# Order of the normalization groups between two passes over an adjacency matrix, and of the second group of the last layer

**Profiler page.** One profiled execution on the slowest core, in us unless ns is written; L12 is line 12 of the kernel. 1 busy time (PEld: TensorE's weight loads), 2 busy tenths in 40 slices (PEclk: granted clock), 3 DMA queues, 4 the chain that ended last, 5 costly groups with the idle time before them and its releaser, 6 DMA issues.

```text
span 1098.6 us, 42005 instructions
## 1 busy us (share of the span) xinstructions
PE 1053.3 (96%) x16560; PEld 683.0 (62%) x16560; DVE 887.3 (81%) x1495; ACT 652.4 (59%) x1614; POOL 60.4 (5%) x137
## 2 busy tenths in 40 slices
PE   7889999999999978999999999999989999999996
PEld 6566666666666655656666666666556565655654
DVE  5998999999999975567887878787788667667675
ACT  2776878787878753323232332323367778788785
POOL 3000000000000001101010110101001000000000
PEclk9999999999999999999999999999999999999998
DMA  9999999999999716888989898989380594444301
GB/s 276 356 354 326 357 362 360 363 364 361 363 363 361 235 38 194 272 282 256 310 273 311 275 309 271 308 275 298 82 160 1 119 217 98 96 96 96 72 0 24
DMA packets 266955, 261.84 MB, mean 238 GB/s; under 512 B 26221, under 2 KB 266901, under 8 KB 266901
## 3 DMA queue, kind: packets, MB, share of 16 engines
q1 hardware_dynamic: 265936, 260.97, 77.9%
q10 hardware_dynamic: 964, 0.15, 0.1%
HBM read 232.25 MB, written 27.53 MB: 236 GB/s over the span
## 4 chain that ended last, share of the span: by engine, by line
PE 91%; DVE 4%; ACT 3%; issue 2%; ACTq 0%; POOL 0%; DVEq 0%; POOLq 0%
PE ps L500 31%; PE ps L542 25%; PE ps L718 8%; PE ps L752 7%; PE ps L754 7%; PE ps L555 7%; PE ps L493 1%; PE ps L526 1%; ACT at L999 1%; PE ps L725 1%; ACT ez L801 1%; DVE at L1095 1%; PE ps L479 1%; DVE hT L1103 1%; PE ps L687 0%
## 5 line engine op out<-in xcount | busy, mean ns | idle before, releaser
L1095 DVE STREAM_TRANSPOSE at<-nat 128x1024 f32<-128x1024 f32 x380 | 436.7, 1209 | 44.4 <-PE ps L555 41.9
L500 PE MATMUL ps<-nat,ez 128*64 128x256 f32 x3200 | 357.7, 382 | 3.6 <-issue 3.1
L542 PE MATMUL ps<-at,xT 32*64 32x512 f32 x3840 | 334.1, 594 | 2.2 <-issue 2.2
L542 PE MATMUL ps<-at,tv 32*64 32x512 f32 x1280 | 322.7, 594 | 0.0
L500 PEld LDWEIGHTS ps<-nat,ez 128*64 128x64 f32 x3200 | 231.3, 137 | 116.4 <-issue 10.3
L999 ACT ACTIVATE at<-ps 128x512 int16<-128x512 f32 (+1 forms) x480 | 218.5, 530 | 58.1 <-PE ps L754 57.7
L1402 DVE CAST wr<-at 128x512 fp32r<-128x512 bf16 (+1 forms) x480 | 172.8, 391 | 74.6 <-ACT at L999 52.5
L846 ACT ACTIVATE work<-at 128x1280 bf16<-128x1280 f32 x154 | 193.4, 1258 | 0.5
L835 ACT ACTIVATE xT<-tv 32x128 f32<-32x128 f32 x480 | 147.5, 307 | 38.5 <-DVE tv L1258 31.4
L555 PEld LDWEIGHTS ps<-at,xT 32*64 32x64 f32 x3840 | 122.3, 131 | 59.8 <-issue 55.5
L542 PEld LDWEIGHTS ps<-at,xT 32*64 32x64 f32 x3840 | 117.4, 131 | 39.7 <-issue 39.4
(11 more groups left out here) (145 smaller groups left out, 646.1 us busy)
## 6 DMA issues: line engine op xcount, KB each, us to landing
nat<-in_adj SPq DMA_DIRECT2D x390, 512.0 KB, 7.4
mask_t<-hT SPq DMA_DIRECT2D x80, 320.0 KB, 7.1
nat<-mask_t SPq DMA_DIRECT2D x64, 320.0 KB, 6.8
at<-mask_t SPq DMA_DIRECT2D x16, 320.0 KB, 10.0
xa<-in_x SPq DMA_DIRECT2D x5, 256.0 KB, 4.8
ez<-xb SPq DMA_DIRECT2D x16, 80.0 KB, 2.2
out_x<-xa SPq DMA_DIRECT2D x16, 80.0 KB, 2.0
W<-in_L_gnn_W_u ACTq DMA_DIRECT2D x2, 16.0 KB, 3.7
```

Source lines behind the costliest of these rows:

```text
L500: return mm(tacc[h * F:(h + 1) * F, 0:PW], ez[:, k, :], nat[:, k, :], start=opens, stop=(k >= K - 2), skip_group_check=True)
L542: last = mm(hacc[h * F:(h + 1) * F, q * BANK:(q + 1) * BANK], x_of_quadrant(par_, q, x, j), cols[:, h, :, :], start=(first and c == 0), st ...
L1095: V.transpose(quad[par_][:, :, GK * grp:GK * (grp + 1), :].rearrange("p c k a -> p k c a"), nat[:, GK * grp:GK * (grp + 1), :].rearrange(" ...
```

**Old kernel.**

- median of 3 runs: 1102.12 us (1101.36 to 1102.85)
- the profiled execution: its time, its span: 1100.35 us, 1098.6 us
- granted TensorE clock, mean: 0.992
- busy: TensorE matmul, weight load: 1053.3 us (96%), 683.0 us (62%)
- busy: VectorE, ScalarE, GpSimd: 887.3 us (81%), 652.4 us (59%), 60.4 us (5%)
- chain that ended last: TensorE, VectorE, ScalarE: 91%, 4%, 3%
- mean DMA rate: 238 GB/s

**Reference program.**

```python
x = _layernorm(x + _L0_gnn_ref(x, adj, ...))     # h = adj @ (adj.T @ e); out = layernorm(h)*gamma + beta + x
x = _layernorm(x + _L1_gnn_ref(x, adj, W, b))    # z = dinv*(x @ W); relu(dinv*(adj.T @ z + z) + b)
x = _layernorm(x + _L2_gnn_ref(t, x, adj))       # 1 - 0.1*x - 0.01*sum(x * (adj @ x))
x = _layernorm(x + _L3_gnn_ref(x, adj, W3, b3))  # ranks of the nonzeros of each row, weights 0.5**(k - pos)
```

**Modification.** Between the passes, TensorE turns all groups of h first; the roots are taken in pairs of h of group t and w of group t - 2 (w of the last two together), kept in a layout of their own (`nm`, `pair_cols`, `h_col`, `w_col`); w has three buffers in turn, and the squares of w go to `ez` instead of the third; GpSimd scales three groups and VectorE two; the inverse degrees are split over two steps; one Sqrt on a constant is issued near the kernel's start. In the last layer, the work of the second group (i == 1) is due up to four steps later than the common distance: outer sum and centring at step 1, square and variance at step 2, roots at step 3.

```diff
--- before.py
+++ after.py
@@ -104,10 +104,25 @@
         mask = [(nat_flat[:, q * 2 * RW:(q + 1) * 2 * RW] if q < NB - 1 else at_flat[1][:, 0:2 * RW]).bitcast(FP8)
                 .rearrange("p (n r) -> p n r", n=KB) for q in range(NB)]
         tT = sb("tT", [P, PW])
+        sm = sb("sm", [P, 7, K])
         tv = [sb(f"tv{i}", [P, JP, F]) for i in range(2)]
         trep = [t[:, :, :].rearrange("p x (j f) -> p x j f", j=JP) for t in xT]
 
         s2 = sb("s2", [P, K, 2 * F], F32R)
+        NORMS = 2 * KB * NB
+        nm = ([tT[:, i * NORMS:(i + 1) * NORMS] for i in range(3)]
+              + [sm[:, 1 + 2 * i:3 + 2 * i, :].rearrange("p a k -> p (a k)") for i in range(2)])
+        w_of = [work[:, i * KB:(i + 1) * KB, :] for i in range(3)]
+
+        def pair_cols(t):
+            return (KB * t, KB) if t < 2 else (2 * KB * (t - 1), 2 * KB)
+
+        def h_col(b):
+            return KB * b if b < 2 else 2 * KB * (b - 1) + KB
+
+        def w_col(b):
+            return 2 * KB * (b + 1) if b + 2 <= NB else 2 * KB * (NB - 1) + KB
+
         spill = work[:, :, :].rearrange("p k f -> p (k f)").bitcast(BF16)
         wr = [sb(f"wr{i}", [P, BANK], F32R) for i in range(4)]
 
@@ -132,7 +147,6 @@
         degq = sb("degq", [P, NP, C])
         deg_flat = degq[:, :, :].rearrange("p n c -> p (n c)")
         dinv = sb("dinv", [P, K])
-        sm = sb("sm", [P, 7, K])
 
         ps = ctx.enter_context(nc.psum_tensor("ps", [P, 8 * BANK], F32))
         hacc = ps[:, 0:NB * BANK]
@@ -237,10 +251,11 @@
         (T_TURN, T_PRODUCT, T_OUTER, T_CENTER, T_SQUARE, T_VAR, T_ROOT, T_INVERSE, T_XT, T_XT_OUT,
          T_XW, T_HIGH, T_LOW) = -1, 0, 1, 3, 4, 5, 6, 6, 8, 9, 10, 11, 12
 
+        SECOND = {T_OUTER: 4, T_CENTER: 2, T_SQUARE: 2, T_VAR: 1, T_ROOT: 1, T_XT: 1}
+
         def due(n, d):
 
-            i, off = divmod(n + LEAD - d, KB)
-            return [i] if off == 0 and 1 <= i < NB else []
+            return [i for i in range(1, NB) if n + LEAD - d - (SECOND.get(d, 0) if i == 1 else 0) == KB * i]
 
         def bank_of(b):
             return hacc[:, b * BANK:(b + 1) * BANK]
@@ -423,9 +438,9 @@
             pool.wait_ge(in_late, 16 * 6)
             pool.wait_ge(v_ready[0], NB)
             pool.memset(par[:, 0:1], LN_EPS).then_inc(eps_ready, 1)
-            for b in range(NB - 1):
-                w, u = hg[b % 2][:, :, :], sm[:, 5, b * KB:(b + 1) * KB]
-                pool.wait_ge(u_done, b + 2)
+            for b in range(NB - 2):
+                w, u = w_of[b % 3], nm[4][:, w_col(b):w_col(b) + KB]
+                pool.wait_ge(u_done, b + 3)
                 pool.tensor_tensor(xb[:, b * KB:(b + 1) * KB, :], w,
                                    u.rearrange("p (n a) -> p n a", a=1).broadcast_to([P, KB, F]),
                                    ALU.mult).then_inc(x_ready[1], 1)
@@ -691,23 +706,27 @@
                     turned(tacc[:, 0:K], dg[0:K, :]).then_inc(dg_done, 1)
             first_pass()
             add_degrees()
-            turn_group(0, 1)
-            for b in range(NB):
-                if b + 2 < NB:
-                    turn_group(0, b + 2)
-
+            for i in range(1, NB):
+                turn_group(0, i)
+            pe.wait_ge(in_late, 16 * 6)
+            for b in range(NB - 2):
                 turn_x(1, b, b, xb, norm_bank(b))
-                ready = [2 * (b - 1), 2 * b - 1] if b else []
-                for grp in ready[:1]:
+                if b:
                     pe.wait_ge(v_ready[1], b)
-                    first_group(1, 0, grp, True)
-                pe.wait_ge(in_late, 16 * 6)
+                    first_group(1, 0, 2 * b - 2, True)
                 project_x(1, b, norm_bank(b), 2)
-                for grp in ready[1:]:
-                    first_group(1, 0, grp, True)
-            pe.wait_ge(v_ready[1], NB)
-            for grp in (NG - 2, NG - 1):
-                first_group(1, 0, grp, True)
+                if b:
+                    first_group(1, 0, 2 * b - 1, True)
+            for b in (NB - 2, NB - 1):
+                turn_x(1, b, b, xb, norm_bank(b))
+            for b in (NB - 2, NB - 1):
+                project_x(1, b, norm_bank(b), 2)
+                pe.wait_ge(v_ready[1], NB - 2)
+                first_group(1, 0, b + 1, True)
+            for b in (NB - 2, NB - 1):
+                pe.wait_ge(v_ready[1], b + 1)
+                first_group(1, 0, 2 * b, True)
+                first_group(1, 0, 2 * b + 1, True)
             second_pass()
 
 
@@ -799,13 +818,19 @@
                 src = turn[b % 2][:, :].rearrange("p (q h f) -> p h q f", q=4, h=2)
                 for k in range(KB):
                     last = nc.scalar.activation(ez[:, b * KB + k, :], src[:, k // 4, k % 4, :], ACT.Square,
-                                                accum_out=sm[:, 1, b * KB + k:b * KB + k + 1])
+                                                accum_out=nm[0][:, h_col(b) + k:h_col(b) + k + 1])
                 last.then_inc(sq_ready[0], 1)
 
+            def pair_root(t):
+
+                lo, n = pair_cols(t)
+                act.wait_ge(var_ready, t + 1)
+                nc.scalar.activation(nm[2][:, lo:lo + n], nm[1][:, lo:lo + n], ACT.Sqrt).then_inc(sd_ready, 1)
+
             def squares_of_w(b):
 
                 act.wait_ge(cen_ready, b + 1)
-                nc.scalar.activation(junk, hg[b % 2], ACT.Square).then_inc(sq_ready[1], 1)
+                nc.scalar.activation(ez[:, b * KB:(b + 1) * KB, :], w_of[b % 3], ACT.Square).then_inc(sq_ready[1], 1)
 
             def turned_out(n, i, src):
 
@@ -893,6 +918,8 @@
             for i, v in ((1, beta), (0, gamma)):
                 act.dma_start(rows[:, i, :], v.rearrange("(a n) -> a n", a=1).broadcast_to([P, F])).then_inc(in_beta, 16)
             act.wait_ge(ident_ready, 2)
+            nc.scalar.activation(sm[:, 3, 0:1], ident[:, 0:1], ACT.Sqrt)
+
             def centered_out(b):
 
                 act.wait_ge(xc_done, b + 1)
@@ -919,20 +946,25 @@
                 act.wait_ge(mask_out[m], 16 * NP)
             extra_out(0)
             squares_of_h(0)
-            for t in range(NB + 1):
-
-                root(t, max(t - 1, 0) * KB, (1 if t in (0, NB) else 2) * KB)
-                if t == 0:
-                    main_out(0, (0, 2))
+            pair_root(0)
+            main_out(0, (0, 2))
+            for t in range(NB):
+                if t:
+                    squares_of_w(t - 1)
+                if t == 1:
+                    act.wait_ge(deg_floor, 1)
+                    nc.scalar.activation(deg_flat[:, K:2 * K], deg_flat[:, 0:K], ACT.Sqrt).then_inc(deg_root, 1)
                 if t + 1 < NB:
                     squares_of_h(t + 1)
-                if t < NB:
-                    squares_of_w(t)
-                if t == 0:
-                    act.wait_ge(deg_floor, 1)
-                    nc.scalar.activation(deg_flat[:, K:2 * K], deg_flat[:, 0:K], ACT.Sqrt).then_inc(deg_root, 1)
                 if t:
-                    turned_out(1, t - 1, norm_bank(t - 1))
+                    pair_root(t)
+                if t >= 3:
+                    turned_out(1, t - 3, norm_bank(t - 3))
+            squares_of_w(NB - 1)
+            turned_out(1, NB - 3, norm_bank(NB - 3))
+            pair_root(NB)
+            for b in (NB - 2, NB - 1):
+                turned_out(1, b, norm_bank(b))
 
             def second_panel(p, par_):
 
@@ -1152,15 +1184,17 @@
                 link(V.tensor_scalar(dinv[:, :], d, 0.0, None, ALU.is_gt))
                 V.tensor_scalar(d, d, 2.0 ** -100, None, ALU.max).then_inc(deg_floor, 1)
 
-            def inverse_degrees():
+            def inverse_degrees(part):
 
                 d, sd, r0, u = (deg_flat[:, i * K:(i + 1) * K] for i in range(4))
-                dve.wait_ge(deg_root, 1)
-                link(V.reciprocal(r0, sd))
-                link(V.scalar_tensor_tensor(u, r0, -0.5, r0, ALU.mult, ALU.mult))
-                link(V.tensor_tensor(u, u, d, ALU.mult))
-                link(V.scalar_tensor_tensor(u, u, 1.5, r0, ALU.add, ALU.mult))
-                link(V.tensor_tensor(dinv[:, :], u, dinv[:, :], ALU.mult))
+                if part == 0:
+                    dve.wait_ge(deg_root, 1)
+                    link(V.reciprocal(r0, sd))
+                    link(V.scalar_tensor_tensor(u, r0, -0.5, r0, ALU.mult, ALU.mult))
+                else:
+                    link(V.tensor_tensor(u, u, d, ALU.mult))
+                    link(V.scalar_tensor_tensor(u, u, 1.5, r0, ALU.add, ALU.mult))
+                    link(V.tensor_tensor(dinv[:, :], u, dinv[:, :], ALU.mult))
 
             def main_out(s, parts):
 
@@ -1181,24 +1215,50 @@
 
 
 
-            def first_norm_ends(b):
-                w = hg[b % 2][:, :, :]
-                u = sm[:, 5, b * KB:(b + 1) * KB]
+            def pair_variance(t):
+
+                lo, n = pair_cols(t)
+                dve.wait_ge(sq_ready[0], min(t + 1, NB))
+                V.tensor_scalar(nm[1][:, lo:lo + n], nm[0][:, lo:lo + n], 1.0 / F, LN_EPS,
```

(81 more changed lines are left out.)

**Estimate beforehand.** TensorE was taken as the bound, its last instruction deciding when the next stage starts. With 0 us between the passes and 3.4 - 1.1 = 2.3 us gained in the last layer, 1102.1 - 2.3 = 1099.8 us, range 1097.3 to 1101.9.

**Effect.** New time over old: 0.9971, so close to no change.

The changed kernel took 1099.89 us (median of 20 runs) where the kernel before took 1103.12 us on the same chip (median of 20): ratio 0.9971, 95% interval 0.9959 to 0.9983, that is 3.2 us less (1.9 to 4.5).

The account below looks back on a forecast made before the run.

Parts of the forecast that it names:

- all of the gain: Last layer: TensorE passes step 1 without its 3.43 us stop; gain 2.3 us, against 0 us between the passes.
- a start of 1102.1 us: Whole kernel: the time before the change, from which the forecast took 2.3 us.
- a stop of 3.4 us gone: Last layer, step 1: TensorE no longer idles for rank bits behind ScalarE's waiting square of the second group; 3.4 us.
- one of 1.1 us new: Last layer: VectorE's 2.5 us block still holds the weights of step 2, stopping TensorE about 1.1 us.
- no gain was forecast: Between the passes: the head start is given back by the end; 0 us, with 2 us either way.
- each root stands behind the next group's squares of h: Between the passes, ScalarE: paired roots come behind another group's squares of h, so a step still takes about 5 us.
- a head start of about 2 us: Between the passes: normalized last group about 2 us earlier, near 426, but TensorE ends at 434.3 against 433.97.
- The forecast 7.8 us of projections and products: End of the stretch between the passes: two projections and six groups of the first product left for TensorE, 7.8 us.
- The table load of 1.28 us: Between the passes: the change removes the Sqrt table load from this stretch; 1.28 us.
- The forecast's way to a slower kernel: Between the passes: TensorE idles, meets projections and products at lower clock, loses some 3 us; 1102.8 us, no own chance given.

**Why the prediction was right in its sum, and which of its terms were off.**

- **Main cause of the result.** In the last layer, ScalarE waited 3.94 us for the operand of the second group's square, with the rank bits of step 1 behind the square in its order, and TensorE stood 3.43 us for those bits. With the square moved to step 2 the bits came first. With the last layer's part alone the kernel took 1100.63 us against 1103.81 us (ratio 0.9974, 0.9960 to 0.9988); with the part between the passes alone 1104.32 us (1.0004, 0.9992 to 1.0016). The prediction put all of the gain here, which held.
- **That the time came so close is in part luck.** 1099.8 us was forecast and 1099.89 us measured. But the forecast took 2.3 us off a start of 1102.1 us, the median of 3 runs, where the 20 runs of the same kernel gave 1103.12 us and the measured gain was 3.2 us: a start 1.0 us too low and a gain 0.9 us too small cancelled.
- The Trainium skill, page "PSUM — Partial Sum Buffer", section "Engine vs sequencer instructions", says that "ScalarE/VectorE/GpSimdE queues are strict FIFO". The traces agree: with only the square and what follows it moved and VectorE's work left in its old block, the stop fell from 3.43 to 1.40 us and moved to the weights.
- **Size of that gain.** The forecast was a stop of 3.4 us gone and one of 1.1 us new, 2.3 us in sum. The traces show 2.11 us from the first counts of step 1 to the projection of the second group (14.59 us before, 12.48 after). The new stop before the weights of step 2 shows 0.62 us of idle time but makes its step 0.99 us longer (2.67 us where it was 1.68), near the forecast 1.1 us. The term left out was a second one: 0.17 us of idle time before a part of the weights of step 4, and 0.41 us more up to the projection (6.34 us where it was 5.93).
- **The measured 3.2 us (1.9 to 4.5) holds the 2.1 us of the traces but is larger.** With only the last layer's square and what follows it moved, the trace shows 1.9 us and the ratio 3.3 us, the same excess. In the trace with only the part between the passes changed, where the last layer's stop still stands with 3.57 us, the counts behind the stop took 0.63 us each instead of 0.38 (granted clock 0.76 in 808 to 816 us), and the stretch from the first counts of step 1 to the projection took 17.32 us. Two other traces with the stop, the kernel before among them, show 0.38 us. Whether the stop often costs a slow stretch too, and so the missing microsecond, is open; nothing here was run to settle it.
- **Between the passes, no gain was forecast, for two reasons.** The first, that each root stands behind the next group's squares of h and so a step still takes 5 us, held: with the roots put ahead of these squares, and the last layer as before, the stretch from the first turned group to the second pass's first sums fell from 41.27 to 38.80 us and the kernel took 1100.50 us against 1103.81 us (ratio 0.9978, 0.9961 to 0.9994). This order together with the last layer's part was not run. The second, that a head start of about 2 us is given back by more work at the end, held: the last normalized group came 2.63 us earlier, and from it to the first sums 8.58 us passed where it had been 5.93 us. The forecast 7.8 us of projections and products stand in the trace as 7.75 us (426.98 to 434.73).
- **The table load of 1.28 us left this stretch, as forecast.** The second group was turned 5.95 us after the first where it was 7.56 us, but the end did not move, for the two reasons above. On the load, the Trainium skill, page "ScalarE: Activation LUTs", section "What ACT_TABLE_LOAD costs", gives about 1283 ns; the trace agrees with 1.28 us. The drain of about 1380 ns that it adds does not show here: in the kernel before, the load began 0.01 us after the squares ahead of it, and the first Sqrt followed it 0.02 us later.
- **The forecast's way to a slower kernel**, that TensorE would idle between the passes, fall to its lower clock and lose some 3 us there, came about only in its first half. The mean granted clock over 393 to 434 us was 0.92 after and 0.96 before, and the first projection took 2.08 us (2.05 us before; the others some 1.1 us). But VectorE, which needs its result, shows no idle time there, and TensorE had caught up before the end: it stood 0.22 us for the last normalized groups. The stretch was 41.21 us after and 41.19 us before.

**What to carry to other kernels.**

An engine that serves a pipeline must not find a waiting side task ahead of the pipeline's next instruction: put the side task behind the step's own work, at the step in which its operand is there. Looking ahead paid here only when what waits longest (the root) went ahead of the work that was brought forward (the squares). When several groups finish together, count the work that is then left behind the last one; here it took back 2.65 us of a head start of 2.63 us.

**What was not expected of the hardware.**

The lower of TensorE's clocks (1.2 of 2.4 GHz) came and went at different places in executions of kernels whose instructions were the same there: in the last layer's counts behind a stop of over 3 us, one trace shows 0.63 us each (stop of 3.57 us) and two show 0.38 us (3.43 and 3.56 us); in the second pass's first panel, the changed kernel's trace shows a granted clock of 0.97 over 434 to 500 us, and the trace of a kernel that differs from it in the last layer alone shows 1.00. One profiled execution of each kernel would have put the change 0.5 us slower (spans of 1098.6 and 1099.1 us), where the medians of 20 put it 3.2 us faster.
